# Two recurrences and an attention stage on eight cores: attention work reordered, GRU reset products and casts placed elsewhere

## What was changed

- Attention, TensorE: projections of chunks 0 and 1, scores 0, projections of 2 and 3, then rows and scores; before, the projection of chunk 3 came after the scores of 0 and 1. Constants of the GRU gates come after the rows and the first transpose.
- Normalisation: variance and power in three groups (chunk 0, chunk 1, chunks 2 and 3) instead of two pairs; VectorE scales chunks 0 and 3 and ScalarE chunks 1 and 2. Only chunk 0 is transposed ahead of the GRU's first products.
- GRU sweep 0 has no reset gate; its bias and input products are put into the sums after the first chunk's products (chunk 0) and in sweep 1 (chunks 1 to 3). ScalarE takes the candidate of sweep 0 at once after the update gate of the same chunk.
- Three casts and sign changes of GRU weights go from VectorE in the attention stage to ScalarE in LSTM sweeps 7 to 9. The last two changes of the LSTM states are taken on VectorE in the attention stage.
- The largest change of the LSTM states is taken per chunk in GRU sweeps 2 and 3, not in one reduction ahead of the GRU.
- The matmuls on `warm_rhs` that fill idle TensorE time are left out in the last LSTM sweep.

```diff
 
         def split_bias(eng, link, src, rest, parts):
 
@@ -402,9 +404,8 @@
 
             def inv_deviation():
 
-                for half in range(2):
-                    at = slice(half * NCH // 2, (half + 1) * NCH // 2)
-                    pool.wait_ge(var_ready, half + 1)
+                for n, at in enumerate(VAR_GROUPS):
+                    pool.wait_ge(var_ready, n + 1)
                     pool.tensor_tensor(rstd[:, at], var_eps[:, at], neg_half[:, at], ALU.pow).then_inc(rstd_ready, 1)
 
             def own_x2():
...
                                    accum_out=square_sum[:, j:j + 1]).then_inc(sq_ready, 1)
 
                 def scale(j):
-                    act.wait_ge(rstd_ready, j // 2 + 1)
+                    act.wait_ge(rstd_ready, j + 1)
                     act.activation(normed[:, j, :], attn(j, 0), ACT.Copy, scale=rstd[:, j:j + 1]).then_inc(norm_step, 1)
 
                 for j in range(first, NCH):
                     take_qkv(j)
-                square(0)
-                square(1)
-                scale(0)
-                square(2)
-                square(3)
+                for j in range(NCH):
+                    square(j)
+                scale(1)
                 scale(2)
 
             def gru(k0, n, rough=0):
                 for s in range(n + 2):
-                    if 0 <= s - 2 < n:
+                    if 0 <= s - 2 < n and k0 + (s - 2) // NCH:
                         k, i = k0 + (s - 2) // NCH, (s - 2) % NCH
                         cand = g_cand16 if k < rough else g_cand
-                        if k:
-                            act.wait_ge(g_cand_pre, nth(s - 2, k0, 1))
-                        else:
-                            act.wait_ge(g_z_pre, s - 1)
+                        act.wait_ge(g_cand_pre, nth(s - 2, k0, 1))
                         act.activation(cand[:, i, :], g_pre(i, 2), ACT.Tanh).then_inc(g_cand_ready, 1)
                     if s < n:
                         k, j = k0 + s // NCH, s % NCH
                         rz, keep = (g_rz16, g_keep16) if k < rough else (g_rz, g_keep)
-                        act.wait_ge(g_r_pre, s + 1)
-                        act.activation(rz[:, j, 0, :], g_pre(j, 0), ACT.Sigmoid).then_inc(g_r_ready, 1)
+                        if k:
+                            act.wait_ge(g_r_pre, nth(s, k0, 1))
+                            act.activation(rz[:, j, 0, :], g_pre(j, 0), ACT.Sigmoid).then_inc(g_r_ready, 1)
                         act.wait_ge(g_z_pre, s + 1)
                         act.activation(rz[:, j, 1, :], g_pre(j, 1), ACT.Sigmoid).then_inc(g_z_ready, 1)
                         act.activation(keep[:, j, :], g_pre(j, 1), ACT.Sigmoid, scale=-1.0).then_inc(g_keep_ready, 1)
+                        if not k:
+
+                            cand = g_cand16 if rough else g_cand
+                            act.activation(cand[:, j, :], g_pre(j, 2), ACT.Tanh).then_inc(g_cand_ready, 1)
 
             FIRST_UNITS = 2
 
...
             act.activation(warm[:, 1:2], warm[:, 0:1], ACT.Sigmoid)
             act.wait_ge(first_in, 16)
             act.activation(wx16[:, 0:2 * D], wx[:, 0:2 * D], ACT.Copy).then_inc(wx16_ready, 1)
-            lstm(0, LSTM_SWEEPS * NCH, LSTM_ROUGH, lambda: take_qkv(0))
+            def rounded(casts_before, dst, src, sign):
+
+                def step():
+                    act.wait_ge(rest_in, 16)
+                    wait(act, gru_cast, casts_before)
+                    act.activation(dst, src, ACT.Copy, scale=sign).then_inc(gru_cast, 1)
+                return step
+
+            PREPARE = {LSTM_ROUGH * NCH + 6: rounded(0, gu_parts[:, 0, :], gu, 1.0),
+                       LSTM_ROUGH * NCH + 10: rounded(1, gu_neg[:, :], gu_parts[:, 0, :], -1.0),
+                       LSTM_ROUGH * NCH + 14: rounded(2, u_neg[:, :], gu[:, 2 * D:3 * D], -1.0),
+                       LSTM_SWEEPS * NCH + LAG - 1: lambda: take_qkv(0)}
+
+            lstm(0, LSTM_SWEEPS * NCH, LSTM_ROUGH, PREPARE)
             attention(1)
             gru(0, GRU_SWEEPS * NCH, GRU_ROUGH)
             experts()
...
                         dve.wait_ge(l_ifo_ready, s + 1)
                         dve.wait_ge(l_g_ready, s + 1)
                         dve.tensor_tensor(ig[:, j, :], ifo[:, j, 0, :], cell[:, j, :], ALU.mult).then_inc(l_ig_ready, 1)
-                    if s >= LAG and before >= rough:
+                    if s >= LAG and before >= rough and not (rough and s >= n):
 
                         change = l_d[before % 2][:, i * CH + 1:(i + 1) * CH + 1]
                         dve.wait_ge(l_h_ready, s - LAG + 1)
...
@@ -676,14 +690,17 @@
                         prep(dve.tensor_tensor(bias_parts[0:32, :], bias_rest[0:32, :], bias_parts[0:32, :], ALU.subtract))
                 return step
 
-            def gu_first():
-                prep(dve.tensor_copy(gu_parts[:, 0, :], gu))
-
-            def gu_negative():
-                dve.wait_ge(prep_step, GU_PART0)
-                prep(dve.tensor_scalar(gu_neg[:, :], gu_parts[:, 0, :], -1.0, None, ALU.mult))
+            def last_changes():
+
+                k = LSTM_SWEEPS - 1
+                for i in (NCH - 2, NCH - 1):
+                    at = slice(i * CH + 1, (i + 1) * CH + 1)
+                    dve.wait_ge(l_h_ready, LSTM_SWEEPS * NCH - (NCH - 1 - i))
+                    dve.wait_ge(l_guess_ready, (LSTM_SWEEPS - LSTM_ROUGH) * NCH - (NCH - 1 - i))
+                    dve.tensor_tensor(l_d[k % 2][:, at], l_h[:, at], l_guess(i), ALU.subtract).then_inc(l_d_ready, 1)
 
             def gu_left():
+                dve.wait_ge(gru_cast, GU_PART0)
                 prep(dve.tensor_tensor(gu_rest[:, :], gu[:, 0:2 * D], gu_parts[:, 0, 0:2 * D], ALU.subtract))
 
             def gu_second():
...
+            PREPARE_GRU = [last_changes, x_and_lnb, gu_left], [gu_second, gu_third]
 
             def attention(beside=((), ())):
                 def masked(j):
...
-                def variance(half):
-
-                    at = slice(half * NCH // 2, (half + 1) * NCH // 2)
-                    dve.wait_ge(sq_ready, (half + 1) * NCH // 2)
+                def variance(n):
+
+                    at = VAR_GROUPS[n]
+                    dve.wait_ge(sq_ready, at.stop)
                     dve.tensor_scalar(var_eps[:, at], square_sum[:, at], 1.0 / D, LN_EPS, ALU.mult, ALU.add).then_inc(var_ready, 1)
 
                 def scale(j):
-                    dve.wait_ge(rstd_ready, j // 2 + 1)
+                    dve.wait_ge(rstd_ready, min(j, len(VAR_GROUPS) - 1) + 1)
                     dve.tensor_scalar(normed[:, j, :], attn(j, 0), rstd[:, j:j + 1], None, ALU.mult).then_inc(norm_step_dve, 1)
...
                     dve.scalar_tensor_tensor(out=x2T[:, at], in0=attn(j, 0), scalar=lnw, in1=x_lnb[:, at],
                                              op0=ALU.mult, op1=ALU.add).then_inc(x2_ready, 1)
 
+                masked(0)
                 for step in beside[0]:
                     step()
-                masked(0)
                 masked(1)
-                for step in beside[1]:
-                    step()
                 variance(0)
                 masked(2)
                 masked(3)
-                scale(1)
+                scale(0)
                 variance(1)
+                for step in beside[1]:
+                    step()
+                variance(2)
                 dve.wait_ge(prep_step, X_LNB)
                 add_x(0)
+                scale(3)
                 add_x(1)
-                scale(3)
                 add_x(2)
                 add_x(3)
 
...
@@ -810,6 +825,8 @@
                         new_state(s - 2)
                     if 0 <= s - 1 < n:
                         candidate_share(s - 1)
+                    if s in beside:
+                        beside[s]()
                     if 0 <= s - 2 < n and k0 + (s - 2) // NCH >= rough and not (ends and s >= n):
...
                 for step in beside[2:3]:
                     step()
 
-            def changes(column, d, sweeps):
-
-                return dve.tensor_reduce(moved[:, column:column + 1], d[(sweeps - 1) % 2][:, 1:T + 1], AX.X, ALU.max,
-                                         apply_absolute_value=True)
+            def changes(column, d):
+
...
                 dve.tensor_scalar(settled[:, :], worst[:, :], SETTLED, None, ALU.is_le).then_inc(settled_step, 1)
 
             lstm(0, LSTM_SWEEPS * NCH, LSTM_ROUGH, PREPARE)
+            def lstm_change(j):
+
+                def step():
+                    at = slice(j * CH + 1, (j + 1) * CH + 1)
+                    dve.wait_ge(l_d_ready, (LSTM_SWEEPS - LSTM_ROUGH) * NCH)
+                    changes(j, l_d[(LSTM_SWEEPS - 1) % 2][:, at]).then_inc(moved_ready, 1)
+                return step
+
             attention(PREPARE_GRU)
-            changes(0, l_d, LSTM_SWEEPS).then_inc(moved_ready, 1)
-            gru(0, GRU_SWEEPS * NCH, GRU_ROUGH, ends=True)
```

(93 more changed lines are left out.)

## The program it belongs to

```python
z = xz_t + prev_h @ Wh                       # LSTM step
next_c = sigmoid(af) * prev_c + sigmoid(ai) * tanh(ag)
next_h = sigmoid(ao) * tanh(next_c)

q, k, v = split(h @ W_qkv + b_qkv, 3)        # no softmax: scores times a band mask
scores = (q @ k.T) / sqrt(C * 32) * band(T, 32)
x = x + layer_norm(scores @ v) * ln_w + ln_b

z = sigmoid(xz_t + h @ U_z + vz)             # GRU step
r = sigmoid(xr_t + h @ U_r + vr)
hh = tanh(xh_t + (r * h) @ U + vh)
h_new = (1 - z) * h + z * hh

gate = softmax(h @ gate_w); top 2, renormalised
out = x + sum_e gate_e * (relu(h @ W1_e + b1_e) @ W2_e + b2_e)
```

## Where the time went without the edit

| | before |
|---|---|
| time, median of 3 | 142.73 us (142.57 to 142.87) |
| the profiled execution's own time | 143.1 us |
| its span, from first to last instruction | 141.3 us (cores 140.4 to 141.3) |
| mean granted clock of the slowest core | 0.963 |
| busy PE / DVE / ACT / POOL | 117.4 / 124.2 / 108.8 / 9.5 us |
| chain that ended last | PE 39%, DVE 32%, issue 12%, ACT 10% |

### Profiler output for the unedited kernel

The page is one execution under the profiler, slowest core; times in us unless marked ns, Lnnn a source line. Parts: engine busy times, 40 slices in busy tenths (PEclk is TensorE's granted clock), DMA queues, the critical chain, the costliest instruction groups (busy, mean ns, idle before and its releaser), DMA issues.

```text
span 141.3 us, 3653 instructions; the slowest of 8 cores (140.4 to 141.3 us)
## 1 busy us (share of the span) xinstructions
PE 117.4 (83%) x1128; PEld 88.0 (62%) x1128; DVE 124.2 (88%) x510; ACT 108.8 (77%) x448; POOL 9.5 (7%) x37
## 2 busy tenths in 40 slices
PE   5668999897877879998779788988889889999920
PEld 2257999694443447986636445866667667759920
DVE  1989899999999999984899999999999999997630
ACT  4366798888889886745899999989899997857700
POOL 7300000000000000012740000000000000000000
PEclk9996899999999999999986999999999999999995
DMA  4333595000000000000000000000000000000010
GB/s 119 110 93 146 144 308 151 5 0 5 2 0 0 0 5 2 0 5 2 0 0 0 2 5 0 2 5 0 2 0 0 5 0 2 2 0 5 0 30 5
DMA packets 2473, 4.11 MB, mean 29 GB/s; under 512 B 136, under 2 KB 1552, under 8 KB 2448
## 3 DMA queue, kind: packets, MB, share of 16 engines
q1 hardware_dynamic: 2304, 3.74, 8.8%
q10 hardware_dynamic: 144, 0.08, 0.4%
HBM read 3.76 MB, written 0.07 MB: 27 GB/s over the span
## 4 chain that ended last, share of the span: by engine, by line
PE 39%; DVE 32%; issue 12%; ACT 10%; POOL 1%; DVEq 1%; POOLq 0%
PE ps L944 39%; DVE g_new L777 8%; DVE l_d L592 4%; DVE g_d L797 3%; DVE g_rough L787 3%; DVE l_ig L585 3%; DVE g_rh L768 2%; DVE l_h L580 2%; ACT g_rz L498 2%; ACT g_rz L496 2%; ACT g_keep L499 2%; ACT g_cand L491 1%; DVE l_c L605 1%; ACT l_ifo L454 1%; DVE pick_gate L555 1%
## 5 line engine op out<-in xcount | busy, mean ns | idle before, releaser
L454 ACT ACTIVATE l_ifo<-ps 128x384 f32<-128x384 f32 (+1 forms) x52 | 25.1, 483 | 0.0
L496 ACT ACTIVATE g_rz<-ps 128x128 f32<-128x128 f32 (+1 forms) x64 | 18.1, 283 | 4.3 <-PE ps L944 2.3
L447 ACT ACTIVATE l_g<-ps 128x128 f32<-128x128 f32 (+1 forms) x52 | 14.5, 279 | 8.1 <-PE ps L944 5.4
L605 DVE TENSOR_TENSOR_SCAN l_c<-l_ifo,l_c,l_ig 128x128 f32<-128x128 f32 (+1 forms) x39 | 18.6, 476 | 0.7
L491 ACT ACTIVATE g_cand<-ps 128x128 f32<-128x128 f32 (+1 forms) x64 | 18.6, 291 | 0.7 <-PE ps L944 0.5
L944 PE MATMUL ps<-warm_rhs 128*128 128x384 bf16 (+1 forms) x67 | 17.6, 367 | 1.5 <-POOL warm_rhs L371 1.5
L499 ACT ACTIVATE g_keep<-ps 128x128 f32<-128x128 f32 (+1 forms) x64 | 18.5, 288 | 0.0
L498 ACT ACTIVATE g_rz<-ps 128x128 f32<-128x128 f32 (+1 forms) x64 | 17.9, 279 | 0.2 <-PE ps L944 0.2
L777 DVE TENSOR_TENSOR g_new<-g_rz,g_cand 128x128 f32<-128x128 f32 (+1 forms) x64 | 16.2, 253 | 0.6 <-ACT g_cand L491 0.4
L452 ACT ACTIVATE l_tc<-l_c 128x128 f32<-128x128 f32 (+1 forms) x52 | 15.9, 305 | 0.8 <-DVE l_c L605 0.8
L944 PE MATMUL ps<-g_d,gu_parts 128*128 128x128 bf16 x64 | 11.4, 224 | 4.1 <-DVE g_d L797 0.9
(11 more groups left out here) (182 smaller groups left out, 290.4 us busy)
## 6 DMA issues: line engine op xcount, KB each, us to landing
w<-in_W SPq DMA_DIRECT2D x1, 1024.0 KB
rest<-in_rest SPq DMA_DIRECT2D x1, 768.0 KB, 5.3
wx_x<-in_wx_x SPq DMA_DIRECT2D x1, 320.0 KB, 4.4
wh<-in_Wh SPq DMA_DIRECT2D x1, 256.0 KB, 2.6
wx_x<-in_wx_x SPq DMA_DIRECT2D x1, 192.0 KB, 4.4
small<-in_small ACTq DMA_DIRECT2D x1, 79.5 KB, 4.6
out<-sums SPq DMA_DIRECT2D x1, 64.0 KB, 1.6
w<-in_W SPq DMA_DIRECT2D x1, 0.5 KB
```

Of the source, the lines that this page charges most:

```text
L447: act.activation(cell[:, j, :], l_pre(j, 3), ACT.Tanh).then_inc(l_g_ready, 1)
L454: act.activation(ifo[:, j, :, :].rearrange("p g t -> p (g t)"), l_pre(j, 0, 3), ACT.Sigmoid).then_inc(l_ifo_ready, 1)
L496: act.activation(rz[:, j, 0, :], g_pre(j, 0), ACT.Sigmoid).then_inc(g_r_ready, 1)
L605: dve.tensor_tensor_scan(l_c[:, j * CH:(j + 1) * CH], ifo[:, j, 1, :], ig[:, j, :], l_c[:, j * CH - 1:j * CH] if j else 0.0, ALU.mult, ALU ...
```

## A guess before measuring

The prediction took TensorE to set the pace first, unbroken from the LSTM's end into attention, then VectorE's first residual add to release the GRU; -1.3 - 1.6 + 0.6 + 0.3 = -2.0 us gave 140.7 us, range 139.6 to 142.2 us.

## On the chip

New time over old: 0.9926, so faster.

| | before | after |
|---|---|---|
| time, median of 7 | 142.57 us (142.39 to 142.97) | 141.65 us (141.13 to 142.14) |
| ratio, 95% interval | | 0.9926 (0.9902 to 0.9951) |
| profiled execution: own time, span | 143.1 us, 141.3 us | 142.14 us, 140.4 us |
| spans of the eight cores | 140.4 to 141.3 us | 139.2 to 140.4 us |

The kernel is 0.92 us faster, 0.7%. The forecast was 140.7 us: right direction, inside the range, but the gain is less than half of the 2.0 us of the sum.

What follows compares the result with a forecast made beforehand.

Steps and rivals of the forecast that it cites:

- the 2.0 us of the sum: Whole kernel: -1.3 - 1.6 + 0.6 + 0.3 = -2.0 us, so 140.7 us, 1.4% faster.
- GRU sweep 0 without its reset gate: GRU sweep 0: less TensorE and ScalarE work per chunk, with the 0.68 us reduction gone, starts sweep 1 another 1.6 us earlier.
- The reduction ahead of the GRU: VectorE before the first share of the new GRU state: the 0.68 us reduction goes, counted within the 1.6 us.
- four small ones in sweeps 2 and 3: Four single-chunk reductions on a busy VectorE in GRU sweeps 2 and 3 cost 0.6 us.
- the attention stage, 1.3 us: End of LSTM into attention: fills and casts gone, projections not queued behind scores; first residual add 1.3 us earlier.
- The prediction's own first sentence: TensorE sets the pace first, unbroken for 10.88 us from the end of the LSTM sweeps into the attention stage.
- The casts on ScalarE, +0.3 us: LSTM sweeps 7 to 9: three casts enter ScalarE, 1 us of 10 free; partly absorbed, they cost 0.3 us.
- The slower outcome of the prediction: Both recurrences: clock falls earlier, stays down longer, casts and reductions cost in full; 143.3 us; slower by over 0.2%: 0.06.

## Review

### Why the forecast had the direction right and the gain twice too large

**The main cause of the gain: GRU sweep 0 without its reset gate.** The prediction took this, together with the reduction ahead of the GRU, for 1.6 us until sweep 1 starts. The traces show 1.00 us from the first residual add to the first scan of sweep 1 (7.23 to 6.23 us). Putting the reset gate back alone gave 7.16 us and a time of 142.43 us against 141.65 us. So the gate is 0.93 of the 1.00 us in this stretch and 0.78 us of the time, out of the measured 0.92 us. With the gate in place the rest of the change gains 0.07 us in this stretch: the first GRU scan is still early, 9.31 us after the start of the last LSTM scan against 10.81 us before, but VectorE then waits for ScalarE ahead of the scans behind it. The mechanism was right, in that each chunk of sweep 0 passes TensorE and ScalarE with less work: the gate scales the state of the sweep before, and sweep 0 has none. The products that were put off come back at up to 0.2 us in sweep 1.

**The reduction ahead of the GRU.** The prediction counted 0.68 us for taking it out of the way, and 0.6 us of cost for four small ones in sweeps 2 and 3. With one reduction ahead again the first GRU scan came 0.59 us later, but sweep 4 started at the same time. Sweep 0 took up 0.34 us of the delay by itself (sweep 1 started 0.25 us late). The rest came back between sweeps 1 and 4, where the four small reductions, 0.28 us each on a VectorE that is always busy, were not there; that these caused it is read from the traces. As a net term the forecast had -0.68 + 0.6 us, which is nearly right (0.0 to 0.1 us measured), but both halves were too large. The 0.68 us had been counted in full ahead of sweep 1, although in the kernel before VectorE waited another 0.42 us for ScalarE's candidate after that reduction, and in the changed kernel it delays sweep 1 by 0.25 us.

**The term that failed: the attention stage, 1.3 us.** The prediction said that the projections no longer queue behind scores and that the first residual add would come 1.3 us earlier. Measured from the last LSTM scan it came 0.41 us earlier. TensorE's work from the first projection to the last rows filled 7.63 us before (56.43 to 64.06 us on core 5) and fills 7.54 us after (56.45 to 63.99 us), with waits for other engines nearly absent in both, so another order had no waits to remove. In both kernels VectorE's first residual add stands right behind the last variance, which waits for the last rows. That TensorE's work sets the stage was shown by taking three products out of the rows: the add came 0.92 us earlier and the time fell to 140.52 us. The new order by itself, put into the kernel before, made it 0.76 us slower (143.32 against 142.56 us), and the old order put into the kernel after made it 0.92 us slower (142.57 us), because VectorE's masks and preparations are ordered to suit one of the two: in the first case mask 2 stood behind the preparations, in the second mask 1 did. The prediction's own first sentence, that TensorE runs unbroken for 10.88 us, was the evidence against its term: an unbroken stretch shortens by work taken out, not by order.

The 0.41 us that are there come mostly from TensorE reaching the stage earlier against the last LSTM scan: its first projection stood 1.11 us ahead of that scan before and 1.44 us after. Neither the casts nor the order make this difference: with the casts back on VectorE it is 1.44 us as well, and with the new order alone in the kernel before it is 1.11 us. It fits the fill products that the last sweep no longer has, but these were not put back in a run, so that part is not shown.

**The casts on ScalarE, +0.3 us.** Right: the LSTM ends 0.32 us later, and with the casts back on VectorE it ends as before, at 141.25 us for the kernel. What the prediction did not see is that VectorE in the new order has idle time for them, 0.71 us ahead of mask 1 and 0.69 us ahead of the last variance (core 2), so this part of the change gives nothing back. In absolute time the first residual add moved by only 0.1 us (64.65 to 64.56 us on core 2): the casts spent what the stage gained.

**The clock.** The slower outcome of the prediction had the clock fall earlier and stay down longer. It did the reverse. In the kernel before all eight cores ran on the lower of the two levels, 1.2 of 2.4 GHz, for 3 to 7 us between 71.9 and 78.8 us; in the kernel after four of eight did and four kept full clock. It goes with the reset gate in sweep 0: in the three kernels that have it there all 24 cores fell, in the five that have not 13 of 40. "TensorE: Matmul & The Clock Gate" of the Trainium skill (Part 1, on the clock gate) says that the clock gate moves between these two levels, and that how busy TensorE has been recently chooses the level. The traces agree in the main: the stretches of 2 us that lie inside such a fall read 0.50, and ahead of it TensorE was busy 1.11 us of 2 (core 2, 70 to 72 us) in the kernel before, against 1.56 us with the late reset products in sweep 1. With the reset gate back in sweep 0 it was busy 1.12 us, and all eight cores fell again. The busy time of one such stretch does not settle it: in the kernel after it was 1.56 us both on core 2, which kept full clock, and on core 5, which fell. The price is small here: cores of the kernel after that fell reached GRU sweep 4 22.13 to 22.15 us after the start of the last LSTM scan (cores 1, 4 and 5; 22.04 us on core 3) and those that did not after 21.87 to 21.98 us, of which cores 0, 6 and 7 had already been 0.1 us ahead at sweep 1.

**What the sum left out.** One of the fp32 GRU sweeps takes 4.12 us before and 3.85 us after (its neighbours take 3.85 us in both), with VectorE idle for 0.15 us without a releaser at 97.8 us on core 6. The same sweep is long in all three kernels with one reduction of 512 elements ahead of the GRU (4.12 us before, 4.12 us with the new order alone, 4.02 us with the reduction put back in the changed kernel) and 3.85 us in the five with four small ones. The changed kernel with the reduction put back gains 0.11 us at a later sweep, so that its whole way from sweep 4 to the last scan is only 0.06 us longer. The cause of these small differences stays open. Against the 0.26 us gained there, the end of the program, from VectorE's last operation on, took 0.25 us longer on core 2; it varies by up to 0.5 us between the cores of one execution.

Side by side, on core 2: the attention stage was forecast at -1.3 us and gave -0.41; sweep 0 at -1.6 and gave -1.00; the way from sweep 1 to sweep 4, with the small reductions and the late reset products, at +0.6 and gave +0.17; the casts at +0.3 and gave +0.32.

### What to carry to other kernels

Before a reorder is given a gain, look at whether the engine that sets the stretch waits in it at all. If the trace shows it busy from end to end, only work taken out of it counts, and the new order has to be checked against the engine that feeds it, since a mask that stood in the right place for the old order can cost 0.5 to 0.8 us in the new one. A gate of a first sweep that nobody reads is work that can be taken out.

Measure a part of a change by marks inside the trace (scan to scan on one core), not by the total time alone: one kernel here ended its arithmetic within 0.1 us of the one it was compared with and still took 1.26 us longer.

### What the runs showed of the hardware

- The end of the program is no constant. From the last arithmetic to the end of the span it was 4.9 to 5.6 us in seven kernels and 6.2 to 7.0 us on every core of the eighth, the changed kernel with one reduction of 512 elements put back ahead of the GRU. There VectorE's instruction stream was the last to end, on core 2 1.5 us behind the others. From 134 to 142 us of core 2 the trace also shows that queue q14, which carries instructions, moved 6 packets where the kernel after moved 5; the sixth starts at 141.5 us, when the span has already ended at 140.8 us, so the span did not wait for it. The cause was not found:

```profile
q14 instruction: 6, 0.05, 2.8%
```

```profile
q14 instruction: 5, 0.04, 1.5%
```

- A small product is not a cheap one: rows 1 to 3 fell from 2.24 to 0.90 us when three fp32 products with 32 output rows were left out, 0.45 us each, while the products with 128 output rows that stayed take 0.30 us each. Part of it is a pause of 0.20 us in the weight loads behind each of the three, which is gone with them.
- A first GRU scan that was 0.59 us late left sweep 1 only 0.25 us late: sweep 0 takes up 0.34 us by itself, though in the kernel after VectorE's busy time reads 1.9 us of 2 and more there (core 2, from 68 us on).
